# Gate layer: group sums of five chunks in the attention's last steps, operands in place, bias and reciprocal later

## What was changed

The transposes and group sums of chunks 0 to 3 move into the attention's steps 6 and 7, and chunk 4 to the attention's last matmuls; chunks 5 to 7 stay behind. The copies of `normed` (VectorE for a chunk, ScalarE for a tile) and of the activated sums go: TensorE reads them where they lie. The bias add leaves the step of the row scales; the last two chunks' adds come behind the batch norm's coefficients. The first tile's logits are taken as soon as chunk 0 is activated; the other seven chunks follow. In a tile, the negated maximum moves from VectorE to ScalarE, and the reciprocal of the exponentials' sum from the tile's end to the next tile's first round. The loops of ScalarE, GpSimd and TensorE are unrolled.

```diff
@@ GpSimd
 def gate_norm():
     pool.wait_ge(G["bn_done"], 1)
-    pool.wait_ge(G["bias_added"], CHUNKS)
...
 gate_norm()
+for c in range(CHUNKS - 2, CHUNKS):
+    add_bias(c)
+step.settle()
@@ ScalarE, attention step c of layer 1 (ga = 2 * (c - 6) for c >= 6)
 exp(s, c, 0)
+evac_rowsT(ga)
 inverse(s, step, c - 1, 1)
+save_sums(ga)
 exp(s, c, 1)
+evac_rowsT(ga + 1)
 inverse(s, step, c, 0)
+save_sums(ga + 1)
@@ ScalarE, gate layer
 def exponentials(t, e):
+    act.wait_ge(top_step, t * 16 + 2)
+    act.activation(minus_top[e][:, :], top8[e][:, 0, :, 0], ACT.Copy, scale=-1.0).then_inc(G["minus_ready"], 1)
     act.wait_ge(G["minus_ready"], t + 1)
...
 def scale_out(t, e):
     act.wait_ge(G["full_ps"], t + 1)
+    act.wait_ge(G["inv_ready"], t + 1)
...
 def gate_tile(t, e):
-        prepare_rows(t + 1, 1 - e)
-        prepare_acts(t + 1, 1 - e)
         evac_hs(t + 1, 1 - e)
...
+for c in range(4, CHUNKS):
+    evac_rowsT(c)
+    save_sums(c)
 evac_hs(0, 0)
 act.wait_ge(G["bn_ready"], 1)
-activate(0); prepare_acts(0, 0); activate(1) ... activate(7); save_logits(0, 0)
+activate(0)
+save_logits(0, 0)
+evac_hs(1, 1)
+save_logits(1, 1)
+for c in range(1, CHUNKS):
+    activate(c)
@@ VectorE
-def gate_copy(c, e):
-    dve.tensor_copy(rows2[e], normed[:, ds(c * 4, 4), 0:DIM]).then_inc(G["copied"], 1)
 def gate_tile(t, e):
...
-            dve.tensor_scalar(minus_top[e][:, :], top8[:, 0, :, 0], -1.0, None, ALU.mult).then_inc(G["minus_ready"], 1)
+        if r == 0 and t:
+            invert(t - 1, 1 - e)
-    dve.wait_ge(G["exp_ready"], t * 2 + 2)
-    step.did(dve.reciprocal(inv_sum[e][:, :], exp_sum[:, :]))
     dve.wait_ge(top_step, t * 16 + 16)
-    step.settle()
     dve.sem_inc(G["top_ready"], 1)
+def invert(t, e):
+    dve.wait_ge(G["exp_ready"], t * 2 + 2)
+    dve.reciprocal(inv_sum[e][:, :], exp_sum[e][:, :]).then_inc(G["inv_ready"], 1)
@@ VectorE, behind the last attention step
     gate_stats_of(last)
+    for c in range(5):
+        group_stats(c)
     gate_rows_of(last)
@@ TensorE, attention step c of layer 1
 transpose_h; transpose_rows(ga); max_scores(c + 1, 0); project_q(c + 2, 0)
+group_sums(ga)
 scores(s, l, c, 1)
+transpose_rows(ga + 1)
 weigh_values(s, c, 0)
 add_weights(s, c, 0)
+group_sums(ga + 1)
@@ TensorE, gate layer
-transpose_rows(0); transpose_rows(1); group_sums(0); ... (one chunk's transposes ahead)
+transpose_rows(4); project_out(S[1], 1, 7, ...); group_sums(4)
+for c in range(5, CHUNKS):
+    transpose_rows(c)
+    group_sums(c)
```

More of the change, by code:

```diff
@@ L225, in build @@
         bn_tmp = sb("bn_tmp", [P, 5])
-        rows2 = [at(first, 1024, "p (t d) -> p t d", t=CHUNK_TILES) for first in (H, PROBS)]
-        rowsT2 = [at(first, 1024, "p (m n) -> p m n", m=KH) for first in (HT, DEN)]
-        hs = [at(i * 256, 256) for i in range(2)]
+        rowsT2 = [at(first, 1024, "p (m n) -> p m n", m=KH) for first in (HT, H)]
+        sums_at = [((c + 4) % CHUNKS) * CHUNK for c in range(CHUNKS)]
+        acts_of = lambda t: groups[:, sums_at[t // 4] + (t % 4) * P:sums_at[t // 4] + (t % 4 + 1) * P]
         hsT = [at(512 + i * 256, 256, "p (k n) -> p k n", k=KH) for i in range(2)]
-        acts = [at(1024 + i * 128, 128) for i in range(2)]
         work = [at(1280 + i * 512, 512) for i in range(2)]
@@ L239, in build @@
         in_part = [at(K16 + i * 256, 256) for i in range(2)]
-        top8 = at(4608, 64, "p (r b n) -> p r b n", r=4, b=2)
+        top8 = [at(4608 + 64 * i, 64, "p (r b n) -> p r b n", r=4, b=2) for i in range(2)]
         minus_top = [sb(f"minus_top{i}", [P, 2]) for i in range(2)]
-        exp_sum = sb("exp_sum", [P, 2])
+        exp_sum = [sb(f"exp_sum{i}", [P, 2]) for i in range(2)]
         inv_sum = [sb(f"inv_sum{i}", [P, 2]) for i in range(2)]
@@ L307, in build @@
         G = {n: sem(f"g_{n}") for n in (
-            "stats rstd_ready h_ready copied bias_added hT_ps hT_sb sums_ps sums_sb bn_done bn_ready hs_ready acts_ready hsT_ps hsT_sb "
-            "logit_ps full_ps work_ready minus_ready exp_ready top_ready taken_ready part_ready sparse_ready sparseT_ps "
+            "stats rstd_ready h_ready hT_ps hT_sb sums_ps sums_sb bn_done bn_ready acts_ready hsT_ps hsT_sb "
+            "logit_ps full_ps work_ready minus_ready exp_ready inv_ready top_ready taken_ready part_ready sparse_ready sparseT_ps "
             "sparseT_sb in_ps in_scaled part_added x_new").split()}
-        start_at_first = [G[n] for n in ("in_scaled", "sums_sb")]
+        start_at_first = [G["in_scaled"]]
         block = ctx.enter_context(nc.Block())
@@ L529, in gate_scales, with add_bias @@
                 pool.tensor_tensor(row_scale[:, :], route_var[:, 0, :], minus_half[:, :], ALU.pow).then_inc(G["rstd_ready"], 1)
+            def add_bias(c):
                 pool.wait_ge(G["h_ready"], c + 1)
                 pool.wait_ge(gate_ready, 2)
-                rows = x[:, ds(c * 4, 4), :]
-                pool.tensor_tensor(rows, rows, bias1[:, :].unsqueeze(1).to_broadcast([P, CHUNK_TILES, DIM]),
-                                   ALU.add).then_inc(G["bias_added"], 1)
+                rows = x[:, 4 * c:4 * c + 4, :]
+                step.did(pool.tensor_tensor(rows, rows, bias1[:, :].unsqueeze(1).to_broadcast([P, CHUNK_TILES, DIM]), ALU.add))
             pool.wait_ge(set_ready, 1)
@@ L548, in _ @@
                         scales(c - 2)
+                        if l == 1:
+                            add_bias(c - 2)
                     if l == 0 and c == 1:
@@ L560, in _ @@
             gate_norm()
[L561 to L567, removed]
+            for c in range(CHUNKS - 2, CHUNKS):
+                add_bias(c)
+            step.settle()
+            for t in range(TILES):
+                gate_tile(t, t % 2)
             for e in range(2):
@@ L639, in inverse, with evac_rowsT, save_sums, activate @@
                 act.activation(inv_den[:, m, :], inv_den[:, m, :], ACT.Exp, scale=-1.0).then_inc(s["inv_ready"], 1)
+            def evac_rowsT(c):
+                act.wait_ge(G["hT_ps"], c + 1)
+                if c == 0:
+                    act.wait_ge(S[1]["q_ps"], 2 * CHUNKS)
+                elif c == 1:
+                    act.wait_ge(S[1]["hT_ps"], CHUNKS)
+                else:
+                    act.wait_ge(G["sums_ps"], c - 1)
+                for k in range(KH):
+                    act.activation(rowsT2[c % 2][:, k, :], (front if c < 4 else mid)[k][:, :], ACT.Copy).then_inc(G["hT_sb"], 1)
+            def save_sums(c):
+                act.wait_ge(G["sums_ps"], c + 1)
+                act.activation(groups[:, sums_at[c]:sums_at[c] + CHUNK], (F0 if c < 4 else score[c % 2])[:, :], ACT.Identity,
+                               bias=bn_cols[:, 0:1]).then_inc(G["sums_sb"], 1)
+            def activate(c):
+                cols = groups[:, sums_at[c]:sums_at[c] + CHUNK]
+                act.activation(cols, cols, ACT.Gelu, bias=bn_tmp[:, 4:5], scale=bn_tmp[:, 2:3]).then_inc(G["acts_ready"], 1)
             def chunk_step(s, l, step, c):
+                ga = 2 * (c - 6) if l == 1 and c >= 6 else None
                 exp(s, c, 0)
@@ L644, in chunk_step @@
                     evac_hT(s, c + 2)
+                if ga is not None:
+                    evac_rowsT(ga)
                 if c:
@@ L763, in _ @@
                 inverse(s, step, CHUNKS - 1, 1)
[L765 to L789, removed]
             def evac_hs(t, e):
@@ L828, in scale_in, with gate_tile @@
                 act.wait_ge(G["in_ps"], t + 1)
-                act.wait_ge(G["top_ready"], t + 1)
+                act.wait_ge(G["inv_ready"], t + 1)
                 act.wait_ge(G["part_added"], t + 1)
                 act.activation(in_part[e], out_banks[e][:, 0:DIM], ACT.Copy, scale=inv_sum[e][:, 1:2]).then_inc(G["in_scaled"], 1)
-            def gate_tile(t, e, ahead=True):
-                if ahead:
-                    prepare_rows(t + 1, 1 - e)
-                    prepare_acts(t + 1, 1 - e)
+            def gate_tile(t, e):
+                if 2 <= t + 1 < TILES:
                     evac_hs(t + 1, 1 - e)
-                if not (isinstance(t, int) and t == 0):
+                if t:
                     rest(t - 1, 1 - e)
@@ L841, in gate_tile @@
                 exponentials(t, e)
-                if not isinstance(t, int) or t >= 2:
+                if t >= 2:
                     scale_in(t - 2, e)
-                if ahead:
+                if 2 <= t + 1 < TILES:
                     save_logits(t + 1, 1 - e)
-                if not (isinstance(t, int) and t == 0):
+                if t:
                     evac_sparse(t - 1)
[L849 to L858, removed]
             act.preload_act_table_set("gelu_and_others")
-            prepare_rows(0, 0)
+            for c in range(4, CHUNKS):
+                evac_rowsT(c)
+                save_sums(c)
             evac_hs(0, 0)
             act.wait_ge(G["bn_ready"], 1)
-            step.did(activate(0))
-            step.settle()
[L865 to L870, removed]
+            activate(0)
```

(86 more changed lines are left out.)

22 lines of the change are left out of this document (4 added, 18 removed).

## The computation

```python
def _gated_bottleneck(x2d, conv_w, conv_b, gamma, beta, lin_w, lin_b):
    xc = jnp.einsum('ngf,gf->ng', x2d.reshape(n, g, 4), conv_w) + conv_b      # group sums
    mean = jnp.mean(xc, axis=0); var = jnp.mean((xc - mean) ** 2, axis=0)     # over all rows
    xn = (xc - mean) * jax.lax.rsqrt(var + BN_EPS) * gamma + beta
    return jax.nn.gelu(xn, approximate=False) @ lin_w.T + lin_b

h = _layernorm(x)                                   # x2d: [4096, 256]
score_out = softmax(_gated_bottleneck(h, so_...))   # and score_in with si_...
s, i = jax.lax.top_k(score_out, 32)
out_branch = zeros.at[i].add((h @ weight)[i] * s)
x_sparse   = zeros.at[i_in].add(h[i_in] * s_in)
in_branch  = x_sparse @ weight
x = x + tanh(g_ffn[1]) * (out_branch + in_branch + bias)
```

## The kernel as it stood

| | us |
|---|---|
| median of 3 runs (lowest to highest) | 803.84 (799.38 to 805.46) |
| the profiled execution's own time; its span | 803.86; 802.0 |
| PE, DVE, ACT, POOL busy over the span | 620.0, 532.0, 411.6, 244.6 |
| 500 to 520 (attention, last steps): PE, DVE, ACT, POOL busy | 18.57, 11.42, 9.46, 5.58 |
| 660 to 700 (gate tiles): PE, DVE, ACT, POOL busy | 27.41, 39.34, 24.89, 24.55; granted clock 0.88 |
| 530 to 540, 540 to 550, 550 to 560, 560 to 570: PE busy | 5.04, 10.00, 9.39, 4.37; granted clock 0.54, 0.95, 1.00, 0.66 |
| chain of waits: shares of PE, issue, DVE, POOL, ACT | 44%, 18%, 14%, 13%, 5% |

### Its profile

One profiled execution on the slowest core, in us unless ns is written; L12 is line 12 of the kernel. 1 busy time (PEld: TensorE's weight loads), 2 busy tenths in 40 slices (PEclk: granted clock), 3 DMA queues, 4 the chain that ended last, 5 costly groups with the idle time before them and its releaser, 6 DMA issues.

```text
span 802.0 us, 11535 instructions
## 1 busy us (share of the span) xinstructions
PE 620.0 (77%) x3411; PEld 342.7 (43%) x3413; DVE 532.0 (66%) x1784; ACT 411.6 (51%) x909; POOL 244.6 (31%) x362
## 2 busy tenths in 40 slices
PE   4679999998876899969899899858656676766662
PEld 3334444445443568727244443434323343433331
DVE  3444887765867642341557665654599999999993
ACT  3366667454431221343666565416765666666662
POOL 2101233113200122121112322230255555566664
PEclk9879999989967799978899999979799989899995
DMA  9660010101100012220100000000000010100101
GB/s 289 257 211 1 1 61 1 61 0 60 60 0 1 1 40 78 66 66 7 60 2 1 1 1 2 1 0 0 0 2 0 0 53 0 53 0 0 53 0 53
DMA packets 24359, 30.96 MB, mean 39 GB/s; under 512 B 1630, under 2 KB 22518, under 8 KB 24054
## 3 DMA queue, kind: packets, MB, share of 16 engines
q1 hardware_dynamic: 22660, 27.16, 10.0%
q0 software_dynamic: 768, 2.10, 0.8%
q10 hardware_dynamic: 882, 1.11, 0.5%
HBM read 16.71 MB, written 13.65 MB: 38 GB/s over the span
## 4 chain that ended last, share of the span: by engine, by line
PE 44%; issue 18%; DVE 14%; POOL 13%; ACT 5%; DMA 3%; POOLq 1%; SPq 0%; ACTq 0%; DVEq 0%
PE bank L1427 7%; POOL arena L512 5%; PE bank L1508 4%; PE bank L1470 4%; DVE max L924 4%; PE bank L1487 3%; PE bank L1491 3%; POOL x L505 3%; POOL arena L519 3%; PE bank L1619 3%; PE bank L1705 2%; PE bank L1630 2%; PE bank L1819 2%; PE bank L1716 2%; PE bank L1421 2%
## 5 line engine op out<-in xcount | busy, mean ns | idle before, releaser
L924 DVE TENSOR_REDUCE max<-bank 128x8 bf16<-128x512 f32 x128 | 79.4, 683 | 85.8 <-PE bank L1442 61.2
L1296 DVE MAX8 arena<-arena 128x8 f32<-128x256 f32 x256 | 95.1, 412 | 12.6 <-ACT arena L800 8.6
L1300 DVE MATCH_REPLACE8 arena<-arena 128x256 f32<-128x256 f32 x256 | 102.8, 406 | 0.0
L1427 PE MATMUL bank<-arena,kvqo 128*128 128x512 f32 x128 | 68.7, 669 | 12.3 <-ACT arena L606 12.3
L512 POOL TENSOR_TENSOR arena<-arena 128x512 f32<-128x512 f32 x32 | 40.7, 1272 | 90.8 <-ACT arena L818 90.8
L1508 PE MATMUL bank<-kvqo,arena 128*128 128x256 f32 x256 | 66.5, 390 | 2.1 <-DVE arena L934 2.1
L1861 PE MATMUL bank<-gate_all,arena 128*128 128x256 f32 x128 | 47.6, 508 | 22.5 <-ACT arena L811 22.5
L401 POOL TENSOR_SCALAR var_eps<-mean_var 128x4 f32<-128x4 f32 x16 | 4.3, 269 | 183.1 <-DVE mean_var L914 183.1
L630 ACT ACTIVATE arena<-bank 128x512 f32<-128x512 f32 x64 | 33.0, 601 | 45.3 <-PE bank L1473 36.6
L1848 PE MATMUL bank<-gate_all,arena 128*128 128x256 f32 x128 | 36.7, 410 | 24.5 <-ACT arena L824 24.0
L1470 PE MATMUL bank<-qT,k_diag 32*128 32x512 f32 x256 | 48.0, 672 | 3.4 <-DVE max L924 2.9
(11 more groups left out here) (237 smaller groups left out, 1389.3 us busy)
## 6 DMA issues: line engine op xcount, KB each, us to landing
rows_back<-normed SPq DMA_DIRECT2D x4, 1024.0 KB, 8.6
rows_norm<-normed SPq DMA_DIRECT2D x8, 512.0 KB, 3.7
normed<-rows_back SPq DMA_DIRECT2D x4, 1024.0 KB, 5.4
out<-x SPq DMA_DIRECT2D x4, 1024.0 KB, 4.4
x<-in_x SPq DMA_DIRECT2D x1, 3072.0 KB, 21.5
heavy_w<-in_heavy_w SPq DMA_DIRECT2D x1, 2048.0 KB, 11.6
x<-in_x SPq DMA_DIRECT2D x2, 512.0 KB, 8.9
kvqo<-in_kvqo SPq DMA_DIRECT2D x2, 512.0 KB, 8.1
```

What stands on the lines that cost most here:

```text
L924: dve.tensor_reduce(max16[:, :, slot0:slot0 + 2], quad[i][:, :].rearrange("p (t h k) -> p t h k", t=CHUNK_TILES, h=2), AX_X, ALU.max).then ...
L1296: dve.max(top8[:, r, br, :], cols).then_inc(top_step, 1)
L1300: dve.match_replace(cols, top8[:, r, br, :], cols, FOUND).then_inc(top_step, 1)
L1427: mm = pe.matmul(front[m][:, :], Wq[l][:, k, m * P:(m + 1) * P], hT[:, k, :], start=(k == 0), stop=(k == KH - 1))
```

## A guess before measuring

Bounds: TensorE and ScalarE alternating for 30 us between last normalized rows and statistics, then VectorE through 32 tiles. Gains 11 - 1 + 11 = 21 us, rounded up for the copies that go: 781 us, 766 to 794 for 8 in 10.

## Measured

Change in run time: -4.0%.

| | before | after |
|---|---|---|
| median (lowest to highest), us | 803.47 (799.38 to 805.46) | 771.26 (771.09 to 771.80) |
| ratio, 95% interval | | 0.9599 (0.9571 to 0.9627) |
| span of the profiled execution, us | 802.0 | 769.2 |

The kernel became 32.2 us faster, 4.0%. The page of the changed kernel opens with these lines; the chain of waits now lies on VectorE for 37%, where it was 14%, and "issue" fell from 18% to 6%.

The account below looks back on a forecast made before the run.

Parts of the forecast that it names:

- the instruction and the busy GpSimd beside it: Gate tiles: the negated maximum holds VectorE up to 1.17 us where GpSimd is busy; without it 6.1 us against about 6.8.
- the reciprocal's later place: Gate tiles: the scaled output waits for the reciprocal, some 1.6 us into the next tile, so not all the gain comes back.
- the circle through the late reciprocal: Gate tiles: ScalarE's order behind the reciprocal makes about 6.4 us at full, 7.4 at low clock; 6.45 taken on average.
- the 11 forecast: Gate tiles: 0.35 us gained in each of 32 tiles, 11 us.
- The attention's steps: Attention steps with little TensorE idle time: four chunks, 11 us of work, go in and lengthen them by some 9 us.
- The stretch from the last rows to the statistics: Behind the attention: statistics come 10 us after the last rows instead of 30; 20 - 9 = 11 us net gain.
- The first tile: Start of the tiles: seven activations stand before the first exponentials, VectorE waits in tile 1's reciprocal; 1 us lost.
- Operands in place: Copies that go: no term of their own, only the rounding up of the 21 us gain.
- The forecast's way to a slower kernel: Attention steps grow 22 us, every tile held at 7.2 us, 13 us over; about 820 us. Slower by over 1%: 0.03.

## Review

### Why the prediction was right, and which step failed

The kernel went from 803.5 to 771.3 us; 781 was forecast, with 766 to 794 as the range.

**The main cause of the outcome** is that VectorE no longer sits out a GpSimd operation in the gate tiles. In the kernel before, the negated maximum, two numbers per partition, took 1.16 to 1.25 us in 22 of 32 tiles and 0.16 us in 10: it was held wherever GpSimd's 1.27 us subtraction of one set of a tile's exponentials from another had begun 0.04 us or more ahead of it. With the negation alone moved to ScalarE, the kernel before took 779.2 us, 26 us less, and 23.3 of these are in the tiles. With everything changed except that the negation stayed on VectorE and the reciprocal at the tile's end, it took 798.5 us against 803.7 on the same chip, and 22 tiles were held as before. So all the rest of the change is worth some 5 us: by the traces 11.2 us gained from attention step 6 to the first max, and 5.4 us lost again in the first tile, where VectorE waits for the exponentials. The forecast named the instruction and the busy GpSimd beside it; that is shown.

**Two parts of the change do the same work.** The forecast treated the reciprocal's later place as a cost alone. In fact it is a second cure. With only the negation put back, the kernel took 781.8 us and 5 negations were held; with the reciprocal back at the tile's end as well, 798.5 us and 22 held. With ScalarE's two copies put back instead of the reciprocal, it took 781.7 us and 6 were held, so it is not the copies that decide. With the reciprocal at the tile's end, ScalarE's exponentials of the finished tile and VectorE's next tile start from the same moment, and the subtraction began 0.2 us ahead of the negation in nearly every held tile. With the later place, ScalarE's scaled output waits for a reciprocal that stands behind the negation: behind one held negation it waited 1.92 us, where it had waited 0.51 us one tile before, and the subtractions that followed held negations began 0.6 to 1.9 us behind the next negation. With the reciprocal at the end that wait is absent. Behind that held negation TensorE's granted clock fell too (0.65 from 644 to 647 us), so how much of the delay is the wait's alone stays open; the effect of the place itself is measured.

**The step that failed** is the circle through the late reciprocal, "about 6.4 us at full and 7.4 at the low clock. I take 6.45 on average". This is the circle in which ScalarE's scaled output waits for the reciprocal and the exponentials, the logits' copy, the sparse evacuation and TensorE's next transposed rows follow it; it was to set the length of a tile. The tile took 6.12 to 6.15 us in 29 of 31 intervals, which is VectorE's own work. Three errors made it. The figure was never worked out: of the circle, beside the reciprocal's place 1.6 us into a tile, only one part was given from the trace, 2.84 us from the evacuation of the sparse rows to that of the next transposed rows at the low clock (2.99 us in the kernel after), and with 6.4 at full and 7.4 at the low clock a granted clock of 0.88, as in the tiles before, gives 6.64, not 6.45. The wait for the reciprocal was laid in series with the rest of ScalarE's round, though it is VectorE that paces it; a round that does not wait for it is shorter than a tile of VectorE: 5.68 us, in the kernel after behind a slow round, and from one GpSimd subtraction to the next with the negation alone put back. And one slow round was charged to VectorE at once: at the low clock ScalarE did need 7.28 us for one round (7.4 was forecast), but the first logits behind it were in SBUF 1.67 us before VectorE wanted them, and the next two rounds took 5.68 us each and made the delay good. Without the one stall of 3.56 us in tile 1, the tiles fell by 22.8 us, against the 11 forecast. These 11.8 us are more than the whole miss of 10; the attention's side came out 2.5 us worse than forecast and hid a part of them.

**The attention's steps** were forecast to grow by 9 us for 11 us of inserted TensorE work; steps 6 and 7 grew by 11.4 and the tail by 1.3, so none of the inserted work was hidden in idle time. TensorE had been busy for 24.5 of the 26.6 us of steps 6 and 7 and was then busy for 33.7 of 38.0: 9.2 us of work came in and 2.2 us of idle time with it, where the forecast let 2 us of the inserted work vanish in idle time. The stretch from the last rows to the statistics fell from 29.9 to 8.7 us, where 30 to 10 was forecast. Together 8.5 us gained instead of 11. With all sums behind the attention but read in place, the kernel took 775.5 us beside 771.1 for one with early sums on the same chip: the early sums themselves are worth 4 us. From step 6 to the first max it took 79.1 us before, 72.0 with the sums late and 67.9 after; the 7 us that are left belong to the copies that went, the earlier first logits and the later bias add together, which no run parts.

**The first tile** was forecast as 1 us lost. The first max came 2.7 us earlier behind the statistics and VectorE stood still for 3.6 us in tile 1: 0.9 us lost, for the reason forecast: seven activations stand before the exponentials that the reciprocal needs, and with them a table load of 1.28 us that was not named.

**Operands in place** were given nothing but the rounding, and in the tiles that is right: with ScalarE's two copies put back the kernel took 771.1 us.

**The forecast's way to a slower kernel**, two attention steps growing by 22 us and every tile at 7.2 us, needed both; steps 6 and 7 grew by about half of that, and the tiles did not go that way at all.

### What to carry to other kernels

Look at the spread of a small instruction's duration, not at its mean: 0.16 or 1.25 us for two numbers is a wait for another engine, and the row of the other engine that ends at the same time names it. Before a delay is charged to the engine that sets the pace, ask how early its input lies ready; a round that is too long now and then, and short enough on average, costs nothing. And where undoing a part gives back less than its worth, another part of the same change may do the same work: one kernel with the part alone and one with both put back tell that. Where two traces differ ahead of everything that was edited, compare the stretches and not only the times.

### What the runs showed of the hardware

Which engine is held turned on a few hundredths of a microsecond: GpSimd's subtraction 0.05 us ahead, and VectorE's negation took 1.25 us; the negation 0.06 us ahead, and it took 0.16 while the subtraction took 1.28. Where the trace has the subtraction ahead by 0.02 us or less, the negation took 0.16 us too and the subtraction 1.30; from 0.04 us on it was held. VectorE's max-8 and match-replace (0.41 us each) and its reciprocal (0.15 us) kept their times beside GpSimd's operations, which have their operands in SBUF as well. And a tile loop can lock two engines into the meeting that costs most: 22 of 32 tiles in both kernels that had the negation on VectorE and the reciprocal at the end, 5 and 6 of 32 in the two that had the reciprocal later.
